# Reordering the work between score pairs in the self-attention stage of a one-core decoder layer

## The edit

The fillers stand behind other score pairs: output groups of sequence t behind heads 7, 11 and 15 in place of 5, 9 and 13, the last group of x behind head 4 in place of 1, the two turns of the maxima behind heads 1 and 7 in place of 0 and 8, and the transposes of query and key both behind head 11 in place of 10 and 12. The rows of the maxima go out from ScalarE's queue in place of the sync queue. The copy of x into its high part, and GpSimd's remainder, are made at the end of the step before. Weight pieces are requested earlier in a step and copied by ScalarE behind head 8 in place of 2. The pieces of `expert_rows` are cleared in steps -2, -1, 13, 14 and 15 in place of one in each of steps 0 to 15.

```diff
+        CLEARED_IN = {-2: (0, 4), -1: (4, 6), NB - 3: (6, 9), NB - 2: (9, 12), NB - 1: (12, NB)}
...
 # sync queue
-            def maxima_in(b, half):
-                for c in range(2):
-                    row = SIDE * c + ROWS
-                    sp.dma_start(q_stack[b.n % STACKS][row:row + 1, QUART * half:QUART * (half + 1), :].bitcast(F32),
-                                 m_rows[half][QUART * c:QUART * (c + 1), :].bitcast(F32)).then_inc(m_in[half], 16)
...
-                if t.inside():
-                    sp.wait_ge(read[BANK["MT1"]], use(i, "MT1"))
-                    maxima_in(t, 1)
                 if l.inside():
...
+                j = i.n - S_FIRST
+                if 0 <= j < S_PIECES:
+                    if j >= 2:
+                        sp.wait_ge(s_lo, j - 1)
+                    sp.dma_start(piece_raw(j), piece_source(j)).then_inc(s_in[j % 2], 16)
                 if x.inside() and x.n < NB - 1:
...
 # TensorE, behind the score pair of head n
-                    if n == 0 and t.inside():
+                    if n == 1 and t.inside():
                         maxima_turned(i, "MT1", 1, t)
-                    if n == 1 and x.inside():
-                        outputs(i, x, GROUPS - 1)
                     if n == 1 and p.inside():
                         qk(i, 0, p)
+                    if n == 4 and x.inside():
+                        outputs(i, x, GROUPS - 1)
                     if n == 4 and p.inside():
                         qk(i, 1, p)
-                    if n == 5 and t.inside():
-                        outputs(i, t, 0)
+                    if n % GH == 3 and n > GH and t.inside():
+                        outputs(i, t, n // GH - 1)
                     if n == 7 and p.inside():
                         fill(i, "V")
...
-                    if n == 8 and s.inside():
+                    if n == 7 and s.inside():
                         maxima_turned(i, "MT0", 0, s)
-                    if n == 9 and t.inside():
-                        outputs(i, t, 1)
-                    if n == 10 and p.inside():
+                    if n == 11 and p.inside():
                         fill(i, "QT")
                         pe.wait_ge(roped, TT * p.n + TT)
                         turn(i, "QT", lambda o, m: t1[:, m, o * P:(o + 1) * P])
-                    if n == 12 and p.inside():
                         fill(i, "KT")
                         turn(i, "KT", lambda o, m: t1[:, m, D + o * P:D + (o + 1) * P])
-                    if n == 13 and t.inside():
-                        outputs(i, t, 2)
...
 # ScalarE
+            def maxima_in(i, name, half, b):
+                act.wait_ge(read[BANK[name]], use(i, name))
+                for c in range(2):
+                    row = SIDE * c + ROWS
+                    act.dma_start(q_stack[b.n % STACKS][row:row + 1, QUART * half:QUART * (half + 1), :].bitcast(F32),
+                                  m_rows[half][QUART * c:QUART * (c + 1), :].bitcast(F32)).then_inc(m_in[half], 16)
+
+            def x_parts(b, i):
+                act.wait_ge(xT_in[b.par], 16 * (b.n // 2 + 1))
+                if i is not None:
+                    act.wait_ge(full[BANK["V"]], use(i, "V"))
+                act.copy(x_hl[:, 0], xT[b.par][:]).then_inc(x_hi, 1)
...
-                    if n == 0 and p.inside():
...
-                        act.copy(x_hl[:, 0], xT[p.par][:]).then_inc(x_hi, 1)
...
+                    if n == 2 and t.inside():
+                        maxima_in(i, "MT1", 1, t)
+                    if n == 8 and s.inside():
+                        maxima_in(i, "MT0", 0, s)
+                    if n == 8 and 0 <= i.n - S_FIRST - 1 < S_PIECES:
...
+                    if n == 12 and (p + 1).inside() and p.inside():
+                        x_parts(p + 1, i)
-                    if n == 10 and p.inside():
+                    if n == 11 and p.inside():
...
                         hi_of(i, "QT", q_hl, q_hi)
-                    if n == 12 and p.inside():
...
                         hi_of(i, "KT", k_hl, k_hi)
...
 # GpSimd
+            def x_rest(b):
+                pool.wait_ge(x_hi, b.n + 1)
+                pool.tensor_tensor(x_hl[:, 1], xT[b.par][:], x_hl[:, 0].bitcast(F32), ALU.subtract).then_inc(x_lo, 1)
...
+                    if (p + 1).inside():
+                        x_rest(p + 1)
```

More of the change, by code:

```diff
@@ L398, in step @@
                     last_group_out(GROUPS - 1)
-                if s.inside():
-                    sp.wait_ge(read[BANK["MT0"]], use(i, "MT0"))
-                    maxima_in(s, 0)
                 if p.inside():
@@ L408, in step @@
                     parts_out(p, 1, k_hl, (0, 0, 1), k_out)
[L409 to L413, removed]
             spare_rows()
@@ L606, in maxima_out @@
                 act.copy(m_rows[c][0:HALF, :], ps_g[BANK[name]][0:HALF, 0:N]).then_inc(read[BANK[name]], 1)
+            def maxima_in(i, name, half, b):
[9 more added lines that the diff above has]
+                act.copy(x_hl[:, 0], xT[b.par][:]).then_inc(x_hi, 1)
             def step(i):
                 p, s, t, x = i + 2, i, i - 1, i - 2
-                if s.inside():
-                    if s.n == 0:
+                for piece in range(*CLEARED_IN.get(i.n, (0, 0))):
+                    if piece == 0:
                         act.wait_ge(rows_zero, 1)
-                    act.dma_start(expert_rows.rearrange("(k p) d -> p k d", p=P)[:, s.n * CLEAR:(s.n + 1) * CLEAR, :],
+                    act.dma_start(expert_rows.rearrange("(k p) d -> p k d", p=P)[:, piece * CLEAR:(piece + 1) * CLEAR, :],
                                   no_rows[:].unsqueeze(1).broadcast_to([P, CLEAR, D])).then_inc(rows_cleared, 16)
                 for n in range(H):
-                    if n == 0 and p.inside():
-                        act.wait_ge(xT_in[p.par], 16 * (p.n // 2 + 1))
-                        if p.n >= 1:
-                            act.wait_ge(full[BANK["V"]], use(i - 1, "V"))
-                        act.copy(x_hl[:, 0], xT[p.par][:]).then_inc(x_hi, 1)
                     if t.inside():
@@ L627, in step @@
                                        ACT.Exp).then_inc(exp_done, 1)
-                    if n == 0 and t.inside():
+                    if n == 1 and t.inside():
                         maxima_out(i, "MT1", 1, t)
-                    if n == 1 and x.inside():
-                        group_out(x, GROUPS - 1)
-                    if n == 2 and 0 <= i.n - S_FIRST - 1 < S_PIECES:
+                    if n == 2 and t.inside():
[3 more added lines that the diff above has]
+                    if n == 8 and 0 <= i.n - S_FIRST - 1 < S_PIECES:
                         j = i.n - S_FIRST - 1
@@ L635, in step @@
                         act.copy(piece_part(0, j), s_raw[j % 2][:, 0:columns_of(j)]).then_inc(s_hi, 1)
-                    if n == 5 and t.inside():
-                        group_out(t, 0)
-                    if n == 8 and s.inside():
+                    if n == 4 and x.inside():
+                        group_out(x, GROUPS - 1)
+                    if n % GH == 3 and n > GH and t.inside():
+                        group_out(t, n // GH - 1)
+                    if n == 7 and s.inside():
                         maxima_out(i, "MT0", 0, s)
-                    if n == 9 and t.inside():
-                        group_out(t, 1)
-                    if n == 10 and p.inside():
+                    if n == 12 and (p + 1).inside() and p.inside():
+                        x_parts(p + 1, i)
+                    if n == 11 and p.inside():
                         if p.n >= 1:
@@ L649, in step @@
                         hi_of(i, "KT", k_hl, k_hi)
-                    if n == 13 and t.inside():
-                        group_out(t, 2)
                     if s.n == 0 and n == 9:
@@ L676, in fold_out @@
                 act.wait_ge(bridge.folded, bridge.FOLDS)
+            x_parts(Step(0, 0), None)
             pipe.steps(act, step)
@@ L790, in step @@
                 if p.inside():
-                    pool.wait_ge(x_hi, p.n + 1)
-                    pool.tensor_tensor(x_hl[:, 1], xT[p.par][:], x_hl[:, 0].bitcast(F32), ALU.subtract).then_inc(x_lo, 1)
                     for tile in range(TT):
@@ L809, in step @@
                     pool.tensor_tensor(piece_part(1, j), raw, piece_part(0, j).bitcast(F32), ALU.subtract).then_inc(s_lo, 1)
+            x_rest(Step(0, 0))
             pipe.steps(pool, step)
```

## The program it belongs to

```python
qkv = x @ qkv_w.T + qkv_b
q, k, v = (qkv[0], qkv[1], qkv[2])          # 16 heads of 16 features
q = q * cos + _rotate_half(q) * sin
k = k * cos + _rotate_half(k) * sin
attn = jnp.einsum('abhqd,abhkd->abhqk', q, k) * scale
attn = jax.nn.softmax(attn, axis=-1)
out = jnp.einsum('abhqk,bhkd->abhqd', attn, v)
out = out @ proj_w.T + proj_b
```

## The kernel as it stood

| what | value |
|---|---|
| median of 3 runs | 965.34 us (965.04 to 970.83) |
| profiled execution, its own time | 957.88 us |
| its span in the trace | 955.9 us |
| mean granted TensorE clock | 0.931 |
| TensorE matmul busy | 832.0 us, 87% |
| VectorE busy | 630.4 us, 66% |
| ScalarE busy | 472.3 us, 49% |
| GpSimd busy | 406.1 us, 42% |

### Profiler output for the unedited kernel

The page is one execution under the profiler, slowest core; times in us unless marked ns, Lnnn a source line. Parts: engine busy times, 40 slices in busy tenths (PEclk is TensorE's granted clock), DMA queues, the critical chain, the costliest instruction groups (busy, mean ns, idle before and its releaser), DMA issues. The chain is left out here.

```text
span 955.9 us, 19396 instructions
## 1 busy us (share of the span) xinstructions
PE 832.0 (87%) x6018; PEld 670.0 (70%) x6019; DVE 630.4 (66%) x1473; ACT 472.3 (49%) x1104; POOL 406.1 (42%) x424
## 2 busy tenths in 40 slices
PE   2589998899999888799999987899979999999993
PEld 2465555555566544588888886688869999988883
DVE  5366777767777761277677767766537777837886
ACT  1125666656666666256655653244424545523443
POOL 4443343333443200477777750177730000057773
PEclk8788999989999986799999999999979999999997
DMA  3785887888887773456666631457544555534642
GB/s 99 230 252 180 247 267 220 264 256 254 254 262 219 247 241 61 79 114 144 141 147 137 140 111 67 147 184 253 204 137 142 174 155 170 160 95 133 198 132 89
DMA packets 194644, 167.37 MB, mean 175 GB/s; under 512 B 82128, under 2 KB 179024, under 8 KB 190928
## 3 DMA queue, kind: packets, MB, share of 16 engines
q1 hardware_dynamic: 177936, 139.22, 51.3%
q0 software_dynamic: 6144, 16.79, 5.4%
q10 hardware_dynamic: 10496, 10.49, 3.4%
HBM read 86.10 MB, written 75.89 MB: 169 GB/s over the span
## 5 line engine op out<-in xcount | busy, mean ns | idle before, releaser
L761 DVE TENSOR_REDUCE neg_m<-ps_s 128x2 f32<-128x512 f32 x256 | 164.4, 686 | 33.3 <-PE ps_s L455 32.9
L626 ACT ACTIVATE probs<-ps_t 128x512 f32<-128x512 f32 x256 | 146.0, 600 | 75.7 <-PE ps_t L461 71.4
L111 PE MATMUL ps_f<-w_cross,w_sgu 128*128 128x512 f32 x552 | 133.6, 392 | 0.6 <-issue 0.6
L455 PE MATMUL ps_s<-k_stack,q_stack 48*128 48x256 f32 x512 | 111.4, 324 | 24.0 <-ACT probs L626 17.6
L2142 POOL DMA_INDIRECT w_gu<-expert_outputs,pos x64 | 65.0, 1015 | 157.2 <-DMA expert_outputs<-low 138.7
L455 PEld LDWEIGHTS ps_s<-k_stack,q_stack 48*128 48x128 f32 x512 | 73.8, 193 | 76.5 <-issue 50.7
L461 PE MATMUL ps_t<-q_stack,k_stack 49*128 49x256 f32 x512 | 115.1, 335 | 2.7 <-ACT probs L626 2.7
L111 PE MATMUL ps_g<-w_qkv,x_hl 128*128 128x512 f32 (+1 forms) x384 | 99.7, 413 | 19.7 <-DVE w_qkv L687 11.4
L111 PEld LDWEIGHTS ps_f<-w_cross,w_sgu 128*128 128x128 f32 x552 | 100.9, 189 | 19.8 <-issue 0.7
L111 PEld LDWEIGHTS ps_g<-w_qkv,x_hl 128*128 128x128 f32 x384 | 72.1, 230 | 42.8 <-issue 12.8
L1716 PEld LDWEIGHTS ps_f<-w_sdn,hid_hl 128*128 128x128 f32 x576 | 74.7, 191 | 14.9 <-DVE hid_hl L2000 4.7
(11 more groups left out here) (209 smaller groups left out, 1649.2 us busy)
## 6 DMA issues: line engine op xcount, KB each, us to landing
q_stack<-stacks SPq DMA_DIRECT2D x16, 896.0 KB, 5.8
k_stack<-stacks SPq DMA_DIRECT2D x16, 896.0 KB, 8.8
stacks<-q_hl SPq DMA_DIRECT2D x48, 256.0 KB, 2.7
stacks<-k_hl SPq DMA_DIRECT2D x48, 256.0 KB, 4.8
expert_rows<-no_rows ACTq DMA_DIRECT2D x16, 640.0 KB, 5.2
low<-expert_rows SPq DMA_DIRECT2D x79, 128.0 KB, 2.1
expert_outputs<-low SPq DMA_DIRECT2D x79, 128.0 KB, 1.8
x2T_parts<-x_hl SPq DMA_DIRECT2D x32, 256.0 KB, 2.3
```

What stands on the lines that cost most here:

```text
L111: last = pe.matmul(out, lhs(l, c), rhs(r, c), start=(n == 0), stop=(n == len(todo) - 1))
L455: by_query = pe.matmul(ps_s[(H * s.n + n) % SCORES][:, k * N:(k + 1) * N], q[q_rows, slab, k * P:(k + 1) * P], kk[q_rows, slab, :], start= ...
L626: act.activation(probs[:, n % RING], ps_t[n % 2].rearrange("p (t q) -> p t q", t=TT), ACT.Exp).then_inc(exp_done, 1)
L761: dve.tensor_reduce(neg_m[c][:, :, row], ps_s[(H * s.n + n) % SCORES].rearrange("p (t k) -> p t k", t=TT), AX.X, ALU.max, negate=True).the ...
```

## On the chip

Run time went up by 6.5%.

The changed kernel takes 1022.03 us (1019.2 to 1026.58) against 965.19 us before, 1.0647 times as long (95% interval 1.0581 to 1.0714): some 57 us slower, where 948 us were forecast.

A forecast was written before the change was run, and what follows sets the result against it. TensorE was taken to set the pace in self-attention, losing time to clock and waits: 965.3 - 14 (feeding and clock) - 5 (waits) + 2 (fill and tail), about 948 us; 8 in 10 between 928 and 967.

The forecast's parts named there:

- TensorE sets the pace of the step and loses time to a fallen clock and to waits: Self-attention step, 189.5 to 210 us: TensorE busy 18.78 of 20.5 us; clock loss about 1.6 us per step, plus waits.
- A better fed start of the step gives 1 us a step of steadier feeding and clock, 14 us in all: Start of each self-attention step: earlier x copy and outputs in the last score pair save about 14 us over 14 steps.
- The four score pairs with no other work between them: Just before the low clock at the step's start: they fed TensorE before its clock fell to 0.53 for 2.8 us.
- 5 us come from waits, most of it the turn of the maxima: TensorE, 66 to 360 us: moving the maxima's turn behind another score pair removes most of its 7.8 us; 5 us counted.
- The row issues add 2.5 us to 12.9 busy on ScalarE, and fit if outputs and projections cover them: ScalarE, each step: two issues of 1.25 us, twice, on 12.91 busy; under 20 us, but only if covered.
- The way to a slower kernel: issues and copies hold up exponentials, 1.5 us a step, 981 us: ScalarE's issue and adjoining query and key copies stall scores: 21 us over 14 steps less 5 gained; slower 0.14.
- 2 us for the fill and the tail: Start and end of the self-attention stage: about 2 us lost, with clearing transfers bunched in the tail.

## Afterwards

### Why the prediction was wrong

The main cause: the change put two DMA issues of 1.20 us into ScalarE's instruction order between the exponentials of heads 8 and 9, next to the copy of the weight piece (0.62 us), where TensorE had only score pairs to do until head 11. In one step read closely (208.9 to 232.7 us of the trace) it waited 1.26 us there, its clock fell to 0.57 for the four microseconds that followed, and the step grew from 20.5 to 23.8 us; the two steps without a weight piece took 20.6 and 20.5. Eight steps in a row have this wait, 1.26 to 1.28 us each, with the clock at 0.50 to 0.56 over the 3 us behind it. Moving that one pair of issues to head 11, and nothing else, gave 981.4 us against 1022.0 for the whole change, by the ratios to the kernel before about 2% longer and not 6.5%. That is some 40 of the 57 us; in the traces 18 of them lie in the nine middle steps, 11 in the last four and 2 before step 1. It is ScalarE's time that counts and not the transfer: with the rows back on the sync queue, where they went out just as soon after their copy, the time was 982.2 us.

- *TensorE sets the pace of the step and loses time to a fallen clock and to waits.* Right, and both got worse.
- *A better fed start of the step gives 1 us a step of steadier feeding and clock, 14 us in all.* This is the step that failed. The granted clock over eight steps went from 0.93 to 0.86, 15 us of loss where a gain was expected. The low stretch at the start of the step did not go: in the step read closely the clock was 0.50 from 210.0 to 213.3 us, and a second stretch came behind head 11. Nor was the gain there with the rows, the clearing of `expert_rows` and GpSimd's order in step 0 put back: the eight steps then ran at 0.94 and took 169.2 us against 164.2 before. The gap at the start of the step was looked at, and the gap that the change opens at heads 8 to 11 was not. (The four score pairs with no other work between them, which were to explain the low clock at the start, are three, the turn of the maxima and a fourth in the trace.)
- *5 us come from waits, most of it the turn of the maxima.* Its 7.8 us did vanish. Waits for exponentials over the same eight steps rose from 11.1 to 28.7 us. Most of this rise comes with the fillers' new places and not with the rows: with rows, clearing and GpSimd's order put back they were still 21.4 us, in 38 waits of at most 0.7 us, and the time was within 0.5% of that before. The total of the waits says less than the one long wait of each step.
- *The row issues add 2.5 us to 12.9 busy on ScalarE, and fit if outputs and projections cover them.* The 2.5 us were right; the condition was stated but not checked head by head. Behind head 2 a filler follows in time; behind head 8 none does. With the same rows on ScalarE's queue in the kernel before, behind heads 1 and 9 where outputs and transposes follow, the time is 966.5 against 964.6 us. So neither the queue nor the amount is the cause, but the place. A sum of busy time over a step cannot show that.
- *The way to a slower kernel: issues and copies hold up exponentials, 1.5 us a step, 981 us.* The right mechanism at under half its size (3.3 us a step), because the clock that fell behind each long wait more than doubled the cost: of 26 us lost over eight steps 15 went to the clock, which the forecast of 981 us left as it was. The copy beside the issue was that of the weight piece and not those of query and key. A slower kernel was given a chance of 0.14.
- *2 us for the fill and the tail.* Mis-sized: with rows, clearing and GpSimd's order in step 0 all put back, 965.8 us remained, 16 us below the 982.2 with the rows alone put back, about half of it before step 1 and half in the last four steps. In the tail three or four clearing issues held ScalarE 2.7 to 3.4 us a time, and with the clearing alone put back the last four steps took 84.6 us in its trace against 96.9, though one trace says little of the tail (with the rows alone on ScalarE's queue in the kernel before it was 10 us longer than before, the median 2 us); the times of that run are too spread to tell. How the half at the start divides between the early clearing and GpSimd's order in step 0 is not settled: the order alone brought step 1 forward by 2.5 us, the clearing alone not at all.
- *The new places of the fillers.* With the rows, the clearing and GpSimd's order put back they, the early copy of x and the weight pieces' new times are together worth nothing: 1.0053 times the time before (1.0001 to 1.0105). At full clock a step with them takes 19.9 us, and one with the old places 19.3.

The copy of the weight piece is the other half of the same gap: moved back to head 2 alone it gave 1.0442 times the time before (1.0353 to 1.0531), about 2% better than the whole change, though its four executions spread over 21 us and by their median it gained 9 us.

### What to carry to other kernels

A DMA issued from a compute engine's queue is an instruction in that engine's order: ask which result of that engine comes next, who waits for it, and whether that engine has other work for the issue's 1.2 us. Check it place by place and not by busy sums, and check the landing too: with the first half's issue at its good place behind head 11, the second half's moved two heads later, to a well covered place, made its consumer wait up to 1.8 us, and the time was 1018.0 and not 981.4 us. And look at what the clock does behind a wait: here over half of the loss in the middle steps was the clock's.

### What the runs showed of the hardware

Two issues of 4 KB row transfers mostly take 1.2 us, on the sync queue (1.25 us in the step read before) and on ScalarE's (1.20) alike. On ScalarE's the engine goes on with the instruction already handed over (0.60 us) and then stands for the other 0.64 us. The Trainium skill, in "DMA: Bandwidth & Descriptors", section "Issuing engines are not separate DMA queues", says that issuing from several engines saves only the sequencer's time to issue, usually small beside the transfer. The traces agree that it is smaller (1.2 us; where TensorE waited for the rows, it went on 6.6 us after the issue), but here its place in the order decided 40 us.

An issue is not of fixed length: one 640 KB clearing transfer took 0.46 us to issue, three together 3.63 us and another time 2.92 us.

TensorE's busy share is no measure of the loss: in steps 14 and 15 after the change TensorE was busy 19.46 of 23.91 and 19.05 of 20.77 us, at a granted clock of 0.50 throughout; before it was busy 14.02 of 16.63 us at 0.79 and 11.20 of 13.84 us at 1.00. In step 15 the slower kernel looks the fuller one (92% against 81%).
